# GELU outputs and final results rounded by VectorE's integer outputs, with ScalarE turning the GELU integers into floats

### Which function is being tuned?

```python
def pwlin_gelu_basic(x):                  # 33 breakpoints on [-4, 4], 0.25 apart
    xq = round(x * 256) / 256
    y = jnp.interp(xq, _PWL_X, _PWL_Y)
    ...
    return round(y * 256) / 256
h = jnp.einsum('bsd,df->bsf', layernorm(h0), w1) + b1      # 256 -> 1024
h = float2fix(pwlin_gelu_basic(float2fix(h, 8)), 8)
out = jnp.einsum('bsf,fd->bsd', h, w2) + b2                # 1024 -> 256
return h0 + float2fix(out, 8)
```

### What was edited?

The interpolation writes 256 times the GELU output into an int32 tile, so that the write rounds it. A new ScalarE operation, `hidden_out`, turns the integers into floats and divides by 256. The final result is scaled by 256 and written as integers in the same operation that adds the bias; the operation that adds the residual divides by 256. A bias times 256 is prepared once. VectorE has no separate rounding any more. The fixed orders of work are written anew on all engines, from the weight preparation to the end; in chunk 3 of ScalarE's order, all SiLUs (`up_silu`) now stand ahead of the GELUs of chunk 2, where three of them stood between these before. The core of the diff:

```diff
-            ring_i = at("ring_i" + tag, ring_at, [P, 4, CH], i32)
+            ring_i = at("ring_i" + tag, ring_at, [P, 6, CH], i32)
...
-            v.fin = ring[:, 0:2, :].rearrange("p a n -> p (a n)")
+            v.yq = ring_i[:, 4:6, :]
+            v.fin = ring_i[:, 0:2, :].rearrange("p a n -> p (a n)")
...
             def gelu_left(c, g):
                 act.wait_ge(seg_ok, KF * c + g + 1)
                 if g >= 2:
-                    act.wait_ge(yq_ok, KF * c + g - 1)
+                    act.wait_ge(hq_ok, KF * c + g - 1)
...
+            def hidden_out(c, g):
+                act.wait_ge(yq_ok, KF * c + g + 1)
+                if g >= 4:
+                    act.wait_ge(ff_ps, KF * c + g - 3)
+                nc.scalar.activation(F[c].hq[:, g % 4, :], F[c].yq[:, g % 2, :], ACT.Copy, scale=1.0 / 256.0).then_inc(hq_ok, 1)
...
             def distance(c, g):
...
                 if g >= 2:
-                    dve.wait_ge(hq_ok, KF * c + g - 1)
+                    dve.wait_ge(yq_ok, KF * c + g - 1)
...
             def rise_by_distance(c, g):
...
-                nc.vector.tensor_tensor(F[c].dx[:, g % 2, :], F[c].dx[:, g % 2, :], F[c].gr[:, g % 2, :], ALU.mult).then_inc(dxg_ok, 1)
+                nc.vector.scalar_tensor_tensor(F[c].dx[:, g % 2, :], F[c].dx[:, g % 2, :], -1.0 / SEG, F[c].gr[:, g % 2, :],
+                                               ALU.mult, ALU.mult).then_inc(dxg_ok, 1)
 
             def interpolate(c, g):
                 dve.wait_ge(dxg_ok, KF * c + g + 1)
-                nc.vector.scalar_tensor_tensor(F[c].dx[:, g % 2, :], F[c].dx[:, g % 2, :], -1.0 / (256.0 * SEG), F[c].gl[:, g % 2, :],
+                nc.vector.scalar_tensor_tensor(F[c].yq[:, g % 2, :], F[c].gl[:, g % 2, :], 256.0, F[c].dx[:, g % 2, :],
                                                ALU.mult, ALU.add).then_inc(yq_ok, 1)
-
-            def round_hidden(c, g):
-                dve.wait_ge(yq_ok, KF * c + g + 1)
-                if g >= 4:
-                    dve.wait_ge(ff_ps, KF * c + g - 3)
-                nc.vector.tensor_scalar(F[c].hq[:, g % 4, :], F[c].dx[:, g % 2, :], ROUND_256, ROUND_256, ALU.add, ALU.subtract
-                                        ).then_inc(hq_ok, 1)
...
-                nc.vector.tensor_tensor(fin[:, cut].rearrange("p (t n) -> p t n", n=D), FPS[c][i][:, :].rearrange("p (t n) -> p t n", n=D),
-                                        b2_sb[:, :].unsqueeze(1).broadcast_to([P, 2, D]), ALU.add).then_inc(fin_ok, 1)
-
-            def final_round(c, i):
...
-                nc.vector.tensor_scalar(fin[:, cut], fin[:, cut], ROUND_256, ROUND_256, ALU.add, ALU.subtract
-                                        ).then_inc(finq_ok, 1)
+                nc.vector.scalar_tensor_tensor(fin[:, cut].rearrange("p (t n) -> p t n", n=D),
+                                               FPS[c][i][:, :].rearrange("p (t n) -> p t n", n=D), 256.0,
+                                               b2_256[:, :].unsqueeze(1).broadcast_to([P, 2, D]), ALU.mult, ALU.add).then_inc(fin_ok, 1)
...
-                nc.vector.tensor_tensor(H[c][:, cut], fin[:, cut], H[c][:, cut], ALU.add).then_inc(fino_ok, 1)
+                nc.vector.scalar_tensor_tensor(H[c][:, cut], F[c].fin[:, cut], 1.0 / 256.0, H[c][:, cut], ALU.mult, ALU.add
+                                               ).then_inc(fino_ok, 1)
...
              gelu_left(3, 6)
-            segment_number(3, 7)
+            gelu_right(3, 6)
+            hidden_out(3, 5)
             quantised(3, 7)
-            gelu_right(3, 6)
             gelu_left(3, 7)
             gelu_right(3, 7)
+            hidden_out(3, 6)
+            hidden_out(3, 7)
```

More of the change, by code:

```diff
@@ L631, in _ @@
             queries_in(0, 1)
-            conv_tanh(0, 1)
             queries_exp(0, 1)
-            conv_split(0, 0)
+            high_part(wpw_hi, wpw_raw, ld_pw, pw_hi_ok)
             norm_in(1, 0)
             norm_in(1, 1)
+            conv_tanh(0, 1)
+            values_in(0, 1)
+            high_part(wup_hi, wup_raw, ld_up, up_hi_ok)
             conv_split(0, 1)
-            high_part(wpw_hi, wpw_raw, ld_pw, pw_hi_ok)
-            widen(0)
-            values_in(0, 1)
+            values_in(1, 0)
+            values_in(1, 1)
             keys_in(1, 0)
             keys_exp(1, 0)
+            widen(0)
             keys_in(1, 1)
@@ L718, in _ @@
             quantised(0, 0)
+            quantised(0, 1)
+            segment_number(0, 1)
+            conv_split(2, 0)
+            conv_split(2, 1)
             gelu_left(0, 0)
-            segment_number(0, 1)
-            quantised(0, 1)
             gelu_right(0, 0)
@@ L727, in _ @@
             widen(2)
+            local_out(2, 0)
+            hidden_out(0, 0)
             segment_number(0, 3)
             quantised(0, 3)
-            local_out(2, 0)
-            local_out(2, 1)
             gelu_left(0, 2)
             gelu_right(0, 2)
[L734 to L738, removed]
+            hidden_out(0, 1)
+            z_square(1, 0)
+            z_square(1, 1)
+            local_out(2, 1)
             gelu_left(0, 3)
             gelu_right(0, 3)
-            z_square(1, 0)
-            attn_out(2, 1)
-            z_square(1, 1)
+            quantised(0, 4)
+            segment_number(0, 4)
+            quantised(0, 5)
+            segment_number(0, 5)
+            gate_tanh(2, 0)
+            gate_tanh(2, 1)
+            hidden_out(0, 2)
             gelu_left(0, 4)
             gelu_right(0, 4)
-            segment_number(0, 5)
-            mix_tanh(2, 0)
+            quantised(0, 6)
+            attn_out(2, 0)
+            hidden_out(0, 3)
+            gelu_left(0, 5)
             segment_number(0, 6)
-            gelu_left(0, 5)
             gelu_right(0, 5)
-            quantised(0, 5)
-            quantised(0, 6)
             quantised(0, 7)
-            mix_tanh(2, 1)
+            hidden_out(0, 4)
+            attn_out(2, 1)
             segment_number(0, 7)
             gelu_left(0, 6)
+            gelu_right(0, 6)
+            mix_tanh(2, 0)
+            hidden_out(0, 5)
             z_mean(1)
-            gelu_right(0, 6)
+            gelu_left(0, 7)
+            gelu_right(0, 7)
+            mix_tanh(2, 1)
+            domain_rows(3)
+            hidden_out(0, 6)
+            z_split(1, 0)
+            z_split(1, 1)
             token_in(3, 0)
             token_in(3, 1)
[L761 to L765, removed]
+            hidden_out(0, 7)
             masked_split(3, 0)
@@ L802, in _ @@
             gelu_right(1, 0)
+            gelu_left(1, 1)
             quantised(1, 1)
+            gelu_right(1, 1)
             quantised(1, 2)
             segment_number(1, 2)
-            gelu_left(1, 1)
-            gelu_right(1, 1)
+            hidden_out(1, 0)
+            segment_number(1, 3)
+            widen(3)
+            quantised(1, 3)
+            local_out(3, 0)
+            local_out(3, 1)
             gelu_left(1, 2)
-            segment_number(1, 3)
+            z_square(2, 0)
@@ L810, in _ @@
+            quantised(1, 4)
             gelu_right(1, 2)
-            quantised(1, 3)
-            widen(3)
+            z_square(2, 1)
             segment_number(1, 4)
-            quantised(1, 4)
-            z_square(2, 0)
-            z_square(2, 1)
+            gate_tanh(3, 0)
+            hidden_out(1, 1)
             gelu_left(1, 3)
             gelu_right(1, 3)
+            hidden_out(1, 2)
+            segment_number(1, 5)
+            quantised(1, 5)
+            gate_tanh(3, 1)
             gelu_left(1, 4)
-            local_out(3, 0)
@@ L821, in _ @@
-            local_out(3, 1)
             gelu_right(1, 4)
-            quantised(1, 5)
+            segment_number(1, 6)
             quantised(1, 6)
-            segment_number(1, 5)
-            segment_number(1, 6)
+            attn_out(3, 0)
+            attn_out(3, 1)
+            hidden_out(1, 3)
             gelu_left(1, 5)
-            gate_tanh(3, 0)
-            gate_tanh(3, 1)
             z_mean(2)
             gelu_right(1, 5)
+            segment_number(1, 7)
+            hidden_out(1, 4)
@@ L845, in _ @@
             up_silu(2, 1)
-            up_silu(2, 2)
-            z_square(3, 0)
+            mix_tanh(3, 1)
             act3_split(2, 0)
             act3_split(2, 1)
+            z_square(3, 0)
+            z_square(3, 1)
+            up_silu(2, 2)
+            up_silu(2, 3)
             act3_split(2, 2)
-            up_silu(2, 3)
-            z_square(3, 1)
+            act3_split(2, 3)
             up_silu(2, 4)
-            act3_split(2, 3)
+            up_silu(2, 5)
             act3_split(2, 4)
-            up_silu(2, 5)
@@ L861, in _ @@
             up_silu(3, 0)
+            up_silu(3, 1)
             n_in(2, 0)
             n_in(2, 1)
+            up_silu(3, 2)
             act3_split(3, 0)
-            up_silu(3, 1)
-            up_silu(3, 2)
+            up_silu(3, 3)
             act3_split(3, 1)
             act3_split(3, 2)
+            act3_split(3, 3)
```

(273 more changed lines are left out.)

447 lines of the change are left out of this document (174 added, 273 removed).

### Where does the old version spend its time?

One profiled execution on the slowest core, in us unless ns is written; L12 is line 12 of the kernel. 1 busy time (PEld: TensorE's weight loads), 2 busy tenths in 40 slices (PEclk: granted clock), 3 DMA queues, 4 the chain that ended last, 5 costly groups with the idle time before them and its releaser, 6 DMA issues.

```text
span 398.8 us, 5134 instructions
## 1 busy us (share of the span) xinstructions
PE 366.9 (92%) x1800; PEld 290.1 (73%) x1800; DVE 341.5 (86%) x643; ACT 218.3 (55%) x354; POOL 55.6 (14%) x51
## 2 busy tenths in 40 slices
PE   0667779999999999999999999999999999999994
PEld 0456567465668887765888888877588988988883
DVE  1458999999989899999998799999687557999996
ACT  3324545557452658765533559975226158959760
POOL 6721282000101017100101010001000110010000
PEclk9987979999999999999999999999999999999998
DMA  3185001003000001000000000000010000000002
GB/s 114 53 331 231 0 13 39 2 0 106 2 0 2 0 0 29 26 1 2 0 29 26 2 0 0 2 2 2 0 53 2 0 2 1 2 0 1 2 1 105
DMA packets 4905, 11.77 MB, mean 30 GB/s; under 512 B 1552, under 2 KB 1936, under 8 KB 4496
## 3 DMA queue, kind: packets, MB, share of 16 engines
q1 hardware_dynamic: 3600, 9.34, 6.2%
q0 software_dynamic: 1280, 2.11, 1.9%
HBM read 9.35 MB, written 2.10 MB: 29 GB/s over the span
## 4 chain that ended last, share of the span: by engine, by line
PE 82%; DVE 8%; POOL 4%; issue 2%; DMA 2%; ACT 2%; DVEq 0%; ACTq 0%
PE pf L1884 24%; PE pa L1884 14%; PE pf L2061 10%; PE pf L2041 5%; PE pa L1976 5%; PE pa L1877 5%; PE pa L2061 3%; PE pa L2041 2%; PE pf L1877 2%; PE pa L1890 2%; PE pf L1976 2%; POOL dom_all L400 2%; PE pa L1917 1%; DMA dom_all<-dommap,ids_sb 1%; PE pa L1949 1%
## 5 line engine op out<-in xcount | busy, mean ns | idle before, releaser
L2061 PE MATMUL pf<-wf,ring 128*128 128x256 f32 x192 | 44.5, 380 | 0.0
L2061 PEld LDWEIGHTS pf<-wf,ring 128*128 128x128 f32 x192 | 36.0, 190 | 6.8 <-issue 1.7
L411 POOL TENSOR_TENSOR msz<-msz,vecs 128x4 f32<-128x4 f32 x4 | 6.3, 1574 | 144.9 <-ACT msz L537 144.9
L554 ACT ACTIVATE sact<-pf 128x512 f32<-128x512 f32 (+1 forms) x18 | 10.7, 597 | 27.5 <-PE pf L1884 27.3
L2041 PE MATMUL pf<-w_hi,ring_r 128*128 128x256 f32 x132 | 24.5, 282 | 0.0
L2041 PE MATMUL pf<-w_lo,ring_r 128*128 128x256 f32 x72 | 20.5, 290 | 1.2 <-DVE ring_r L1199 1.2
L1884 PE MATMUL pf<-fx_hi,wup_lo 128*128 128x512 f32 x66 | 21.2, 403 | 0.0
L2041 PEld LDWEIGHTS pf<-w_hi,ring_r 128*128 128x128 f32 x132 | 20.7, 188 | 0.0
L1884 PE MATMUL pf<-fx_hi,wup_hi 128*128 128x512 f32 x66 | 20.7, 395 | 0.0
L1884 PE MATMUL pf<-fx_lo,wup_hi 128*128 128x512 f32 x66 | 20.7, 395 | 0.0
L1890 PE MATMUL pa<-idents,base 128*128 128x128 f32 x48 | 8.2, 323 | 11.7 <-DMA base<-emb,ids_sb 9.4
(11 more groups left out here) (304 smaller groups left out, 1046.3 us busy)
## 6 DMA issues: line engine op xcount, KB each, us to landing
out<-resid SPq DMA_DIRECT2D x8, 256.0 KB, 2.0
wup_lo_raw<-w_up SPq DMA_DIRECT2D x1, 1408.0 KB, 8.7
wf_lo_raw<-w_f SPq DMA_DIRECT2D x1, 1024.0 KB, 12.0
wf<-w_f SPq DMA_DIRECT2D x1, 1024.0 KB, 4.9
wqkv_lo_raw<-w_qkv SPq DMA_DIRECT2D x1, 768.0 KB, 4.3
w_lo_raw<-w SPq DMA_DIRECT2D x1, 768.0 KB, 10.1
wmix<-w_mix SPq DMA_DIRECT2D x1, 512.0 KB, 5.8
wexp_lo_raw<-w_exp SPq DMA_DIRECT2D x1, 256.0 KB, 3.1
```

What stands on the lines that cost most here:

```text
L2061: mm = nc.tensor.matmul(FPS[c][t // 2][:, (t % 2) * D:(t % 2 + 1) * D], F[c].hq[:, g % 4, t * P:(t + 1) * P], wf2[:, g, :], start=(g == 0 ...
```

### How long did it take before?

| what | value |
|---|---|
| time, median of three | 401.81 us (400.62 to 402.12) |
| profiled execution: time, span | 400.93 us, 398.8 us |
| busy: TensorE matmuls | 366.9 us, 92% |
| busy: VectorE | 341.5 us, 86% |
| busy: ScalarE | 218.3 us, 55% |
| chain that ended last | PE 82%, DVE 8%, POOL 4% |

### What was expected?

The prediction took TensorE to bound the kernel where the change acts. Its terms were 401.8 - 0.9 - 1 + 1 = 400.9 us; it predicted 400.8 us, with a range from 397.5 to 404.5.

### What happened to the run time?

The kernel now needs 1.3% less time.

| | before | after |
|---|---|---|
| median | 401.97 us (400.62 to 403.71, 4 runs) | 397.03 us (395.65 to 397.79, 4 runs) |
| ratio | | 0.9869 (95% interval 0.9829 to 0.9908) |
| profiled execution | 400.93 us, span 398.8 us | 397.79 us, span 395.7 us |
| busy: TensorE, VectorE, ScalarE | 366.9, 341.5, 218.3 us | 367.0, 329.4, 232.7 us |

The kernel is 1.3% faster, 4.9 us between the medians (before has one run more here than in the first table). The profiled execution of after is the slowest of its four, so the two traces differ by 3.1 us only.

What follows compares the result with a forecast made beforehand.

Steps and rivals of the forecast that it cites:

- within 0.5%: Whole kernel: time stays within 0.5% of before, chance 0.42; faster by over 0.5% had 0.36, slower 0.22.
- the new order of the middle may give back another 1 us: Middle of the kernel: the new order cuts TensorE's waits for VectorE by 1 us, a guess within 0.5 and 2.
- The end: Chain's end: two of the eight removed final roundings, 0.44 us each, go for good, 0.9 us with their issue.
- VectorE's 13 us count for little: Middle: 32 roundings, 13.4 us, leave VectorE, but this counts only where TensorE waits for it, which is little.
- About 1 us of new idle time through ScalarE: Near the end: ScalarE, busy for 50.4 of 52 us between 330 and 382 us, adds about 1 us idle time.
- The warning on the other side: Last two chunks: ScalarE waits at Copies for VectorE and becomes the bound, about 405 us; slower by over 0.5%: 0.22.

### Why was the prediction wrong?

The forecast was 400.8 us (its terms add up to 400.9) with a range down to 397.5, and "within 0.5%" as the likeliest case. The kernel takes 397.03 us where it took 401.97.

**The main cause of the gain is the new order of the early work, above all of the first 100 us, which has nothing to do with the integers.** With this order alone on the old kernel, up to 140 us, it took 399.23 us, a ratio of 0.9945 (0.9924 to 0.9966) or 2.2 us. With the old early order put back into the changed kernel it took 400.74 us, and only 0.3% of the 1.3% was left (0.997, 0.994 to 1.0). In eight traces a fixed point near 100 us, the second transpose of chunk 1's tile y on TensorE, comes at 100.5 us on average with the new early order and at 103.2 us with the old one; TensorE has the same operations ahead of it in all eight.

Two things are seen to change there. The first is TensorE's waits. Before, between 40 and 60 us, TensorE waited 1.1, 3.5 and 0.5 us, the longest for chunk 1's normalised tokens, `base_b`; after, only one wait, of 2.9 us, is left. Lines of TensorE and VectorE, first before, then after (start us, us, operation, and the idle time ahead of it):

```profile
51.79 1.97 PE L1890 MATMUL pf<-idents,base_b 128*128 128x128 f32 x8 [3.51 <-DVE base_b L1017]
50.36 1.37 DVE L1017 TENSOR_SCALAR base_b<-resid,mv,rs 128x256 f32<-128x256 f32 x4
```

```profile
54.76 0.73 PE L1880 MATMUL pf<-ax_hi_b,wqkv_lo 128*128 128x512 f32 x2 [2.94 <-DVE ax_lo_b L1075]
48.94 1.57 DVE L1058 TENSOR_SCALAR base_b<-resid,mv,rs 128x256 f32<-128x256 f32 x4
```

After, VectorE begins these tokens 1.4 us earlier, and a product of chunk 0 stands ahead of their transposes on TensorE, which then start without a wait. VectorE is full in both (19.9 and 19.7 of 20 us), so what it does first bears on what TensorE gets. TensorE is busy for 16.9 of the 20 us, where it was for 14.9.

The second is TensorE's granted clock. Before, it falls from full speed (1.00, 2.4 GHz) to the lower level (0.50, 1.2 GHz) twice between 50 and 64 us: once at the end of the wait of 3.5 us, and again from about 58 to 61.5 us, when TensorE has been busy again since the pause of 0.5 us at 56 us. After, it falls once, behind the wait of 2.9 us, and is full from 59 us on. The windows (us, busy us of PE, PEld, DVE, ACT, POOL, clock, DMA), first before, then after:

```profile
50.00:64.00 14.00, 11.69 (x50) 9.74 (x51) 13.92 (x29) 6.87 (x12) 10.99 (x9) 0.76 0.11 28
```

```profile
50.00:64.00 14.00, 11.06 (x54) 8.86 (x53) 14.00 (x24) 10.05 (x15) 11.56 (x9) 0.88 0.10 30
```

All four traces with the old early order have 0.76 in this stretch, all four with the new one 0.88. Over 14 us that is 1.7 us of full speed, an estimate from these rows, out of the 2.6 us at the fixed point. No run separates the clock from the waits, and why the clock falls a second time is not shown.

**The step that failed: "the new order of the middle may give back another 1 us".** Time won back from TensorE's waits for VectorE was right in kind, but the term was looked for in the wrong place and was too small. The prediction reasoned about the GELU stages, where the named change acts, and put the reorderings of the first 140 us at nothing, though the trace before showed TensorE waiting for VectorE there. They measured 2.2 us by the ratio of the run with this part alone, 2.6 us at the fixed point in the traces. Behind it the middle gave little: from the fixed point to the end the changed kernel takes 294.8 us (295.2 with the old early part), and the old kernel with integer final results alone takes 295.4. By these single traces the GELU integers, their Copies and the late order together are worth 0.2 to 0.6 us.

**The end: right.** Two roundings of 0.44 us were to leave the chain's end for 0.9 us. The kernel before with only this part changed took 400.55 us beside 401.88, a ratio of 0.9969 with an interval of 0.9947 to 0.999, and its trace has an end of 2.74 us in place of 3.67.

**VectorE's 13 us count for little: borne out in the net, not by itself.** VectorE's busy time fell by 12.1 us, and TensorE's stayed (366.9 and 367.0 us). The changed kernel with the old early order took 400.74 us, and the old kernel with integer final results alone 400.55 us, so that taking the GELU roundings from VectorE, with the Copies and the late order that came with it, won nothing that shows. No run takes the roundings from the old order without loading ScalarE.

**About 1 us of new idle time through ScalarE: wrong.** Between 200 and 382 us TensorE has no wait for ScalarE. The load was overstated: 50.4 of 52 us were forecast between 330 and 382 us, and 46.4 measured. All 16 Copies of the last two chunks were counted into this stretch, and only 13 run in it. And each was counted at its full 0.63 us, but the next operation starts before a Copy ends. Two lines of ScalarE's timeline after (start us, us, operation):

```profile
341.20 0.63 ACT L601 ACTIVATE ring<-ring_i 128x512 f32<-128x512 int32 x1
341.72 0.72 ACT L594 ACTIVATE ring<-ring_i,vecs 128x512 f32<-128x512 int32 x1
```

The next one starts 0.52 us after the Copy. Over the whole kernel ScalarE's busy time rose by 14.4 us; with the two saved table loads of 1.28 us added back, that is 17.0 us for 32 Copies, or 0.53 us each. The Trainium skill, "ScalarE: Activation LUTs", section "What ACT_TABLE_LOAD costs", says that back-to-back ACTIVATEs overlap by about 93 ns. The trace has 110 ns here, close to it.

**The warning on the other side had a true core.** The strongest rival was that ScalarE with its Copies bounds the last chunks. With the Copies in the old order, each ahead of the left GELU two groups later, it happened: 414.4 us, with 9.6 us of TensorE's waits for ScalarE behind 260 us. In the order of the changed kernel it did not.

**The integers do have a part: the new late order needs them.** With the new order and the old roundings the kernel took 402.8 us. The chain over its last 65 us ran almost only through VectorE, and from the fixed point to the end it needed 300.3 us in place of 294.8. So the integers don't make the old kernel faster in the middle; they keep the new order from being slower.

The parts don't close exactly. The early part (0.9945) times the changed kernel with the old early part (0.997) makes 0.9915, or 3.4 us, against 0.9869 measured, with an interval up to 0.9908. The traces give 2.6 us early, as a mean, and 1.5 us behind it (296.3 less 294.8), of which 0.9 us is the end: 4.1 of the 4.9 us between the medians. Among traces with the same early order the fixed point itself moves by up to 2.1 us, so what is left is not put down to anything. Which single move among the first 100 us is worth most was not tried.

### What carries over to other kernels?

When a change also rewrites the order of work, read its whole diff for moves, and set each beside the waits of the bounding engine in that stretch; the part that the change is named for can be the smaller one. Where TensorE is full, work taken from another engine may buy nothing by itself, as here, but it may be what lets a different order run. A load estimate for ScalarE goes by start to start of neighbours, not by the duration of one. Look at the granted clock in short stretches: the mean of 40 to 60 us was 0.87 on both sides and hid a fall that ran on past 60 us. And an old and a new order can't be joined anywhere: with the seam at about 115 us TensorE lost 2.6 us in new waits there, with the seam at about 140 us nothing.

### What did the runs show of the hardware?

- An integer output of VectorE's scalar_tensor_tensor on 128x512 costs nothing that shows: 687 ns, with float output 685 ns.
- A table load on ScalarE (the switch to another set of functions) costs 1.3 us in all here. ScalarE's timeline after (start us, us, operation):

```profile
334.02 0.68 ACT L573 ACTIVATE ring_i<-pf,b 128x512 int32<-128x512 f32 x1
334.72 1.28 ACT L588 ACT_TABLE_LOAD   x1
336.01 0.63 ACT L588 ACTIVATE ring<-ring_i 128x512 f32<-128x512 int32 x1
```

The operation ahead ends at 334.70 and the next begins at 336.01 us. The Trainium skill, "ScalarE: Activation LUTs", section "What ACT_TABLE_LOAD costs", gives 1283 ns for the load, as here, and 1380 ns more for a drain at each switch. These lines leave no room for the drain, so here the measurement decides.
